# Self scores of two attention layers: the attention vector as the stationary operand, four node blocks in one product

## The chip, the cores and the metric

The kernel runs on one core of one Trainium2 chip. The metric is the device time of one execution in microseconds (us), as the median of several runs. Lower is better.

## The reference, cut to what matters

The program is a graph network of six layers over 6250 nodes with 128 features and 100,000 edges. The first two layers are attention layers (GATv2), in which every node also has an edge to itself:

```python
def gatv2_layer(x, Wl, bl, Wr, br, att, Wres, bias, src, dst):
    xl = x @ Wl.T + bl
    xr = x @ Wr.T + br
    m = jax.nn.leaky_relu(xl[src] + xr[dst], 0.2)
    e = m @ att
    emax = jax.ops.segment_max(e, dst, num_segments=N)
    ex = jnp.exp(e - emax[dst])
    denom = jax.ops.segment_sum(ex, dst, num_segments=N)
    alpha = ex / denom[dst]
    out = jax.ops.segment_sum(alpha[:, None] * xl[src], dst, num_segments=N)
    return out + x @ Wres.T + bias
loops = jnp.arange(N)                      # every node is its own neighbour too
src = jnp.concatenate([edge_index[0], loops])
dst = jnp.concatenate([edge_index[1], loops])
```

For the edge of a node to itself, `e` is the self score: leaky_relu(x (Wl + Wr)^T + bl + br) times `att`, one number for each node and layer. The change is about how these numbers are made.

## The kernel before, in words

Nodes are padded to 49 windows of 128; 49 windows are 7 batches (`NBATCH`) of 7 windows (`BATCH`). Edges are sorted by target node and lie in 832 tiles of 128 edges; four tiles make a group, so a sweep over the edges has 208 groups. For each attention layer there is a stage over nodes (`attention_nodes`, L559) that makes `xl` and keeps the transposed node features `hT` in SBUF, and then a stage over edges (`attention_sweep`, L729). The engines of a stage run their own instruction lists and meet at semaphores; a stage begins on all engines when the one before has ended on all. The order within each engine is written out by hand (`run_batches` for batches, `run_groups` for groups of edges; a number in front of a step is its lag in batches or groups).

`attention_sweep` begins with three pieces of work over nodes, before the groups:

- `right_b` (PE, L876) and `right_taken` (DVE, L941): `xr` for 7 batches; DVE adds the bias, SP stores it (L811).
- `both_b` (PE, L883): for each batch, two fp32 products with the summed weights as the stationary side, one of 512 moving columns (windows 0 to 3) and one of 384 (windows 4 to 6). Each fp32 product is two PE instructions. They go to PSUM banks 4 and 5, or 6 and 7, by turns. `biased_b` (ACT, L827) adds the bias, `own_leaky_b` (DVE, L950) makes the leaky ReLU in `own_leaky`, features on partitions and nodes along the free axis.
- `own_b` (PE, L892) and `own_taken` (DVE, L956): the self scores. `own_b` makes seven products for a batch, with `own_leaky` of one window as the stationary side (128x128) and the attention vector as one moving column; the result has the nodes on the partitions, which is how `self_score` is read later (L543). `own_taken` copies seven columns from PSUM.

PE's order over the batches is both 0, both 1, own 0, both 2, own 1, ..., both 6, own 5, own 6, because `run_batches([(0, both_b), (1, own_b)])` (L901) gives own a lag of one. DVE's order is leaky 0, leaky 1, taken 0, leaky 2, taken 1 and so on (L963). `both_b(b)` waits for `own_taken(b - 2)` (L884), because it writes the same banks; here "taken" is counted by `s_own_taken`. In what follows this piece of work (both, biased, leaky, own, taken) is called the self-score phase.

After the phase DVE sets three buffers (L965 to L967), copies the attention vector over all 128 columns of `att_all` (L969), and starts on the groups with `hot_g` (L1003). PE waits for all of it (`s_init`, `s_own_taken`, L902 to L904) and starts on the groups with `z_g` (L906). The groups need rows of `xl` that POOL gathers with indirect DMAs, four for each group (`gather_rows`, L500). POOL starts on them at once when the stage begins, and has a ring of 8 groups (`UNROLL`); the gather for group g waits until `total_g(g - 8)` on PE (L930, `s_total`) has read the slot. SP loads `xr` rows and lists of targets for each group (L815).

Of the kernel before, what the change touches and what calls it, by code (L numbers as in the profile page):

```python
# [19 lines left out]
P = 128  # L20
# [13 lines left out]
BATCH = 7  # L34
# [9 lines left out]
ALU = mybir.AluOpType  # L44
ACT = mybir.ActivationFunctionType
AX = mybir.AxisListType
# [3 lines left out]
def wait(eng, sem, value):  # L50

    if isinstance(value, int) and value <= 0:
        return
    eng.wait_ge(sem, value)


def uses(q, r, ring):

    return r * (UNROLL // ring) + q // ring


def run_groups(eng, groups, stages):

    last = max(lag for entry in stages for lag, _ in (entry if isinstance(entry, list) else [entry]))

    def step(place):

        for entry in stages:  # L70
            if isinstance(entry, list):
                for j in range(GROUP):
                    for lag, f in entry:
                        if place(lag):
                            f(*place(lag), j)
            elif place(entry[0]):
                entry[1](*place(entry[0]))

    def peeled(g):
        step(lambda lag: (g - lag, (g - lag) % UNROLL, (g - lag) // UNROLL) if 0 <= g - lag < groups else None)  # L80

    head = 2 * UNROLL
    for g in range(head):
        peeled(g)
    with eng.Fori(head // UNROLL, groups // UNROLL) as r:
        for q in range(UNROLL):
            step(lambda lag: (r * UNROLL + (q - lag), (q - lag) % UNROLL, r + (q - lag) // UNROLL))
    for g in range(groups, groups + last):
        peeled(g)


def run_batches(stages):

    for step in range(NBATCH + max(lag for lag, _ in stages)):
        for lag, f in stages:
            if 0 <= step - lag < NBATCH:
                f(step - lag)
# [23 lines left out]
def bcast_mid(ap, n):  # L121

    return ap.unsqueeze(1).to_broadcast([ap.shape[0], n, ap.shape[1]])
# [605 lines left out]
def attention_sweep(nc, t, layer):  # L729
# [7 lines left out]
    with nc.cleanup_on_exit(), ExitStack() as ctx:  # L737
        def sem(name):
            return nc.alloc_semaphore(f"as{layer}" + "_" + name)

        def sb(name, shape, dt=F32):
            return ctx.enter_context(nc.sbuf_tensor(f"as{layer}_" + name, shape, dt))
# [7 lines left out]
        att_all = sb("att_all", [P, P])  # L750
# [10 lines left out]
        own_leaky = sb("own_leaky", [P, 2, BATCH, P])  # L761
        banks = ctx.enter_context(nc.psum_tensor(f"as{layer}_banks", [P, 8, 512], F32))
# [10 lines left out]
        s_own_leaky = sem("s_own_leaky")  # L773
        s_own = sem("s_own")
        s_own_taken = sem("s_own_taken")
        s_init = sem("s_init")
        s_pace = sem("s_pace")
        s_gathered = [sem(f"s_gathered{q}") for q in range(UNROLL)]
# [18 lines left out]
        def half(bank, c):  # L797

            n = 4 if c == 0 else 3
            return banks[:, bank + c, 0:n * P], slice(4 * c, 4 * c + n)  # L800

        with nc.Block() as block:
            @block.gpsimd
            def _(pool):
                gather_rows(pool, t, groups, t.xl[layer], D, rows, s_total, s_gathered)
# [68 lines left out]
            @block.tensor  # L874
            def _(pe):
                def right_b(b):  # L876
                    wait(pe, s_right_taken, b - 1)
                    for w in range(BATCH):
                        last = pe.matmul(banks[:, 2 * (b % 2) + w // 4, (w % 4) * P:(w % 4 + 1) * P], t.hT[:, b * BATCH + w, :],
                                         t.att_wt[layer][:, 1, :], start=True, stop=True)  # L880
                    last.then_inc(s_right, 1)

                def both_b(b):  # L883
                    wait(pe, s_own_taken, b - 1)  # L884
                    for c in range(2):
                        out, windows = half(4 + 2 * (b % 2), c)
                        last = pe.matmul(out, t.att_wsum[layer][:, :],
                                         t.hT[:, b * BATCH + windows.start:b * BATCH + windows.stop, :].rearrange("p w n -> p (w n)"),
                                         start=True, stop=True)
                    last.then_inc(s_both, 1)  # L890

                def own_b(b):  # L892
                    pe.wait_ge(s_own_leaky, b + 1)
                    for w in range(BATCH):
                        last = pe.matmul(banks[:, 5 + 2 * (b % 2), 3 * P + w:3 * P + w + 1], own_leaky[:, b % 2, w, :],
                                         t.att_cols[layer][:, 2:3], start=True, stop=True)
                    last.then_inc(s_own, 1)

                for b in range(NBATCH):
                    right_b(b)  # L900
                run_batches([(0, both_b), (1, own_b)])  # L901
                pe.wait_ge(s_init, 2)  # L902
                pe.wait_ge(s_right_taken, NBATCH)
                pe.wait_ge(s_own_taken, NBATCH)  # L904

                def z_g(g, q, r):  # L906
                    wait(pe, s_gathered[q], 16 * GROUP * (r + 1))
                    wait(pe, s_window[q % 4], 16 * (GROUP + 1) * (uses(q, r, 4) + 1))
                    wait(pe, s_hot, g + 1)
                    wait(pe, s_leaky, g - 1)  # L910
                    for j in range(GROUP):
                        out = z[:, q % 2, j * P:(j + 1) * P]
                        pe.matmul(out, rows[:, q, j, 0:D], t.ident[:, :], start=True, stop=False, skip_group_check=True)  # L913
                        last = pe.matmul(out, xr[:, q % 4, j, :], hot_t[:, q % 4, j, :], start=False, stop=True, skip_group_check=True)  # L914
                    last.then_inc(s_z, 1)

                def score_g(g, q, r):
                    wait(pe, s_leaky, g + 1)
                    wait(pe, s_tmax, g - 1)
                    pe.matmul(score[:, q % 2].rearrange("p j e -> p (j e)"), att_all[:, :], leaky[:, q % 2, :],  # L920
                              start=True, stop=True).then_inc(s_score, 1)

                def turn_g(g, q, r):
                    wait(pe, s_exps, g + 1)
                    wait(pe, s_weight, g - 1)
                    for j in range(GROUP):
                        last = pe.transpose(turned[:, q % 2, j, :], weight_t[:, q % 2, j, :], t.ident[:, :])
                    last.then_inc(s_turned, 1)

                def total_g(g, q, r):  # L930
                    wait(pe, s_weight, g + 1)
                    wait(pe, s_acc, GROUP * g)
                    for j in range(GROUP):
                        last = pe.matmul(total[:, j // 2, (j % 2) * C:(j % 2 + 1) * C], weight[:, q % 2, j, :], rows[:, q, j, :],  # L934
                                         start=True, stop=True)
                    last.then_inc(s_total, 1)
                run_groups(pe, groups, [(1, z_g), (4, turn_g), (2, score_g), (5, total_g)])

            @block.vector
            def _(dve):  # L940
# [8 lines left out]

                def own_leaky_b(b):  # L950
                    dve.wait_ge(s_biased, b + 1)
                    wait(dve, s_own, b - 1)
                    dve.scalar_tensor_tensor(out=own_leaky[:, b % 2], in0=biased[:, b % 2], scalar=0.2, in1=biased[:, b % 2],
                                             op0=ALU.mult, op1=ALU.max).then_inc(s_own_leaky, 1)

                def own_taken(b):  # L956
                    dve.wait_ge(s_own, b + 1)
                    dve.tensor_copy(t.self_score[layer][:, b * BATCH:(b + 1) * BATCH],
                                    banks[:, 5 + 2 * (b % 2), 3 * P:3 * P + BATCH]).then_inc(s_own_taken, 1)

                for b in range(NBATCH):
                    right_taken(b)
                run_batches([(0, own_leaky_b), (1, own_taken)])  # L963

                dve.memset(rows[:, :, :, D:], 1.0)  # L965
                dve.memset(run_max[:, 0:1], -BIG)
                dve.memset(acc[:, 3, GROUP - 1, 0:C], 0.0).then_inc(s_init, 1)  # L967
                dve.wait_ge(s_init, 1)
                dve.tensor_copy(att_all[:, :], t.att_cols[layer][:, 2:3].to_broadcast([P, P])).then_inc(s_init, 1)  # L969

                def leaky_g(g, q, r):
                    wait(dve, s_relu, g + 1)
# [1503 lines left out]
```

## Time and profile before

| | |
|---|---|
| time, median of 3 runs | 6136.23 us (6131.18 to 6136.6) |
| time of the profiled execution | 6138.07 us |
| span of the profiled execution (first to last instruction) | 6136.3 us |
| mean granted TensorE clock | 0.875 of full |
| busy: PE, DVE, POOL, ACT | 74%, 68%, 68%, 43% of the span |
| self-score phase of layer 1, from first `both` product to `hot_g` | 236.5 to 273.7 us |
| self-score phase of layer 2, the same | 1400.6 to 1439.1 us |

The two phases together are some 76 us of 6136. Busy shares are means over all stages, so they say little of this phase; what counts there is which wait ends last. PE is the engine of the matmuls; its weight loads (PEld) are shown apart and overlap with it. A row of the timeline that says x4 or x14 is a merged run of instructions of one line, and its length is from the start of the first to the end of the last. DVE instructions of one run may begin shortly before the one ahead has ended. Matmul ends are modelled.

### The profile page before, as it was taken

The page shows a single profiled execution, that of the slowest core. Times are in us where ns is not written, and L with a number is a line of the kernel's source. Part 1 is how long each engine was busy: PE and PEld are TensorE (multiplying, and loading weights), DVE is VectorE, ACT ScalarE, POOL GpSimd, SP SyncE. Part 2 cuts the span into 40 slices and gives each one's busy share as a digit, 9 for nine tenths or more (in the row PEclk, how much of TensorE's full clock was granted, in tenths as well). Part 3 has the DMA queues.
Part 4 walks back from the last instruction along what each step waited for, and adds up shares of the span by engine and source line. Part 5 has one row for each costly group of instructions (what it writes and reads, how often), then busy time and mean ns, then how long its engine had stood idle before and what let it go on. Part 6 is the DMA issues. An engine that isn't in the chain of part 4 may idle for free. (4 is left out here: it accounts for less than half of the span.)

```text
span 6136.3 us, 137016 instructions
## 1 busy us (share of the span) xinstructions
PE 4566.6 (74%) x27964; PEld 3686.4 (60%) x27964; DVE 4155.8 (68%) x15471; ACT 2649.5 (43%) x7433; POOL 4201.2 (68%) x4750
## 2 busy tenths in 40 slices
PE   1788888868888888589999987999999844444443
PEld 0577777767777777467777765666666533333332
DVE  5377777765777777479999984877777644444444
ACT  0266666634666666412222225888888610000003
POOL 1377777745777777377777764777777667777774
PEclk9799999988999999799999998999999965555556
DMA  4487787866777787489999872555555535555552
GB/s 124 127 193 184 183 184 184 183 149 158 185 183 183 184 184 183 136 205 222 215 211 210 209 189 78 159 154 153 154 151 153 153 94 105 106 106 105 106 106 68
DMA packets 1321267, 969.32 MB, mean 158 GB/s; under 512 B 176533, under 2 KB 1250263, under 8 KB 1320901
## 3 DMA queue, kind: packets, MB, share of 16 engines
q1 hardware_dynamic: 747253, 443.66, 27.9%
q0 software_dynamic: 139056, 288.54, 21.8%
q10 hardware_dynamic: 434800, 235.47, 15.6%
q14 instruction: 115, 0.94, 0.1%
q8 instruction: 43, 0.70, 0.0%
HBM read 601.69 MB, written 374.60 MB: 159 GB/s over the span
## 5 line engine op out<-in xcount | busy, mean ns | idle before, releaser
L507 POOL DMA_INDIRECT as_rows<-xl,src x1664 | 1587.7, 954 | 648.4 <-issue 505.1
L507 POOL DMA_INDIRECT es_rows<-sv,src x832 | 817.1, 982 | 253.5 <-issue 251.7
L507 POOL DMA_INDIRECT ms_rows<-ha,src x832 | 796.8, 958 | 273.6 <-issue 251.6
L507 POOL DMA_INDIRECT ns_rows<-xd,src x832 | 790.3, 950 | 263.3 <-issue 253.2
L913 PE MATMUL as_banks<-ident,as_rows 128*128 128x128 f32 x3328 | 677.2, 285 | 315.5 <-DMA as_rows<-xl,src 304.6
L2213 PE MATMUL ns_total<-ns_rows,ns_pick 128*128 128x129 f32 x1664 | 429.9, 439 | 637.8 <-DMA ns_rows<-xd,src 606.8
L2213 PEld LDWEIGHTS ns_total<-ns_rows,ns_pick 128*128 128x128 f32 x1664 | 372.7, 329 | 695.0 <-DVE ns_pick L2225 459.0
L913 PEld LDWEIGHTS as_banks<-ident,as_rows 128*128 128x128 f32 x3328 | 507.5, 192 | 381.5 <-issue 374.5
L914 PE MATMUL as_banks<-as_hot_t,as_xr 128*128 128x128 f32 x3328 | 648.1, 277 | 0.0
L2225 DVE TENSOR_SCALAR ns_pick<-iota_f,dstrel 128x128 f32<-128x128 f32 x832 | 261.7, 315 | 564.3 <-PE ns_total L2213 564.3
L974 DVE SCALAR_TENSOR_TENSOR as_leaky<-as_banks,as_leaky 128x512 f32<-128x512 f32 x416 | 287.5, 691 | 474.2 <-ACT as_leaky L852 442.8
L852 ACT ACTIVATE as_leaky<-as_banks 128x512 f32<-128x512 f32 x416 | 248.4, 597 | 808.2 <-PE as_banks L914 770.8
L1015 DVE SCALAR_TENSOR_TENSOR as_acc<-as_acc,as_rescale,as_banks 128x129 f32<-128x129 f32 x1664 | 578.9, 348 | 17.7 <-PE as_banks L934 10.4
L934 PEld LDWEIGHTS as_banks<-as_rows,as_weight 128*128 128x128 f32 x3328 | 438.1, 192 | 209.2 <-issue 199.5
L1974 DVE SCALAR_TENSOR_TENSOR es_acc<-es_acc,same,es_total 128x256 f32<-128x256 f32 x832 | 393.7, 473 | 213.6 <-PE es_total L1918 212.7
L870 ACT ACTIVATE as_weight_t<-as_masked,as_minus_max 128x128 f32<-128x128 f32 x1664 | 527.7, 396 | 0.0
L914 PEld LDWEIGHTS as_banks<-as_hot_t,as_xr 128*128 128x128 f32 x3328 | 509.6, 193 | 0.0
L2368 ACT ACTIVATE nn_scaled<-x3b,nn_acc 128x128 f32<-128x128 f32 x49 | 15.1, 398 | 1066.5 <-DMA nn_acc<-slab_norm 1066.5
L934 PE MATMUL as_banks<-as_rows,as_weight 128*128 128x129 f32 x3328 | 441.5, 275 | 10.9 <-DVE as_acc L1015 10.9
L920 PE MATMUL as_banks<-as_leaky,as_att_all 128*128 128x512 f32 x832 | 426.8, 595 | 0.0
L982 DVE CUSTOM_DVE_ANT_0 as_masked<-as_banks,as_masked 128x128 f32<-128x128 f32 x1664 | 384.5, 287 | 60.2 <-PE as_banks L920 53.4
L1376 ACT ACTIVATE ms_hidden<-ms_banks 128x512 f32<-128x512 f32 x208 | 124.2, 597 | 667.0 <-PE ms_banks L1412 600.9
(362 smaller groups left out, 10758.5 us busy)
## 6 DMA issues: line engine op xcount, KB each, us to landing
slab_att<-as_acc ACTq DMA_DIRECT2D x416, 260.0 KB
as_xr<-xr SPq DMA_DIRECT2D x1664, 64.0 KB
slab_equi<-es_acc SPq DMA_DIRECT2D x208, 512.0 KB
slab_max<-ms_acc ACTq DMA_DIRECT2D x208, 258.0 KB
slab_norm<-ns_acc SPq DMA_DIRECT2D x208, 258.0 KB
as_dst_row<-dst_rows SPq DMA_DIRECT2D x416, 128.0 KB
ms_hb<-hb SPq DMA_DIRECT2D x832, 64.0 KB
as_rows<-xl,src POOLq DMA_INDIRECT x1664
```

What stands on the lines that cost most here:

```text
L507: pool.indirect_dma_start(out=rows[:, q, j, 0:width], out_offset=None, in_=table, in_offset=bass.IndirectOffsetOnAxis(ap=t.src[:, n:n + 1] ...
L870: last = act.activation(weight_t[:, q % 2, j, :], masked[:, q % 2, j, :], ACT.Exp, bias=minus_max[:, q % 4, j:j + 1])
L913: pe.matmul(out, rows[:, q, j, 0:D], t.ident[:, :], start=True, stop=False, skip_group_check=True)
L914: last = pe.matmul(out, xr[:, q % 4, j, :], hot_t[:, q % 4, j, :], start=False, stop=True, skip_group_check=True)
L920: pe.matmul(score[:, q % 2].rearrange("p j e -> p (j e)"), att_all[:, :], leaky[:, q % 2, :], start=True, stop=True).then_inc(s_score, 1)
L934: last = pe.matmul(total[:, j // 2, (j % 2) * C:(j % 2 + 1) * C], weight[:, q % 2, j, :], rows[:, q, j, :], start=True, stop=True)
L974: dve.scalar_tensor_tensor(out=leaky[:, q % 2, :], in0=z[:, q % 2, :], scalar=0.2, in1=leaky[:, q % 2, :], op0=ALU.mult, op1=ALU.add).then ...
L982: last = dve.tensor_tensor_reduce(masked[:, q % 2, j, :], score[:, q % 2, j, :], masked[:, q % 2, j, :], 1.0, -BIG, ALU.add, ALU.max, tile ...
L1015: dve.scalar_tensor_tensor(out=acc[:, q % 4, j, 0:C], in0=before, scalar=rescale[:, q % 4, j:j + 1], in1=total[:, j // 2, (j % 2) * C:(j % ...
L1974: dve.scalar_tensor_tensor(out=acc[:, q % 4, j, :], in0=before, scalar=t.same[:, bass.ds(g * GROUP + j, 1)], in1=total[:, j, :], op0=ALU.m ...
L2213: last = pe.matmul(total[:, q % 2, j // 2, (j % 2) * C:(j % 2 + 1) * C], pick[:, q % 2, j, :], rows[:, q, j, :], start=True, stop=True)
L2225: dve.tensor_scalar(pick[:, q % 2, j, :], t.iota_f[:, :], t.dstrel[:, bass.ds(g * GROUP + j, 1)], None, ALU.is_equal).then_inc(s_pick, 1)
```

## The change

In both attention layers:

- `own_b` makes two products for a batch instead of seven. The stationary side is now `att_all` (the attention vector in all 128 columns), the moving side is `own_leaky` of four windows at once (512 columns) and of the other three (384). Every partition of the result holds the scores of all nodes of these windows, in the whole of the two banks that `both_b` of the same batch used.
- `own_taken` now picks each node's own score: two DVE multiplications of the PSUM banks with the identity matrix (512 and 384 columns), written over `own_leaky`, and after them a DVE reduction of 128 x 7 x 128 to 128 x 7. `s_own_taken` is counted at the end of the multiplications; a new semaphore `s_own_score` is counted at the end of the reduction, and `own_leaky_b` waits for that.
- The copy to `att_all` moves from the end of the phase to DVE's first instruction of the stage, and PE waits for it before the first `both`. After the three buffers DVE waits for its own semaphore.

```diff
--- before.py
+++ after.py
@@ -773,6 +773,7 @@
         s_own_leaky = sem("s_own_leaky")
         s_own = sem("s_own")
         s_own_taken = sem("s_own_taken")
+        s_own_score = sem("s_own_score")
         s_init = sem("s_init")
         s_pace = sem("s_pace")
         s_gathered = [sem(f"s_gathered{q}") for q in range(UNROLL)]
@@ -891,13 +892,14 @@
 
                 def own_b(b):
                     pe.wait_ge(s_own_leaky, b + 1)
-                    for w in range(BATCH):
-                        last = pe.matmul(banks[:, 5 + 2 * (b % 2), 3 * P + w:3 * P + w + 1], own_leaky[:, b % 2, w, :],
-                                         t.att_cols[layer][:, 2:3], start=True, stop=True)
+                    for c in range(2):
+                        out, windows = half(4 + 2 * (b % 2), c)
+                        last = pe.matmul(out, att_all[:, :], own_leaky[:, b % 2, windows, :].rearrange("p w n -> p (w n)"), start=True, stop=True)
                     last.then_inc(s_own, 1)
 
                 for b in range(NBATCH):
                     right_b(b)
+                pe.wait_ge(s_init, 1)
                 run_batches([(0, both_b), (1, own_b)])
                 pe.wait_ge(s_init, 2)
                 pe.wait_ge(s_right_taken, NBATCH)
@@ -949,15 +951,21 @@
 
                 def own_leaky_b(b):
                     dve.wait_ge(s_biased, b + 1)
-                    wait(dve, s_own, b - 1)
+                    wait(dve, s_own_score, b - 1)
                     dve.scalar_tensor_tensor(out=own_leaky[:, b % 2], in0=biased[:, b % 2], scalar=0.2, in1=biased[:, b % 2],
                                              op0=ALU.mult, op1=ALU.max).then_inc(s_own_leaky, 1)
 
                 def own_taken(b):
                     dve.wait_ge(s_own, b + 1)
-                    dve.tensor_copy(t.self_score[layer][:, b * BATCH:(b + 1) * BATCH],
-                                    banks[:, 5 + 2 * (b % 2), 3 * P:3 * P + BATCH]).then_inc(s_own_taken, 1)
-
+                    for c in range(2):
+                        source, windows = half(4 + 2 * (b % 2), c)
+                        last = dve.tensor_tensor(own_leaky[:, b % 2, windows, :], source.rearrange("p (w n) -> p w n", n=P),
+                                                 bcast_mid(t.ident[:, :], windows.stop - windows.start), ALU.mult)
+                    last.then_inc(s_own_taken, 1)
+                    dve.wait_ge(s_own_taken, b + 1)
+                    dve.tensor_reduce(t.self_score[layer][:, b * BATCH:(b + 1) * BATCH], own_leaky[:, b % 2], AX.X, ALU.add).then_inc(s_own_score, 1)
+
+                dve.tensor_copy(att_all[:, :], t.att_cols[layer][:, 2:3].to_broadcast([P, P])).then_inc(s_init, 1)
                 for b in range(NBATCH):
                     right_taken(b)
                 run_batches([(0, own_leaky_b), (1, own_taken)])
@@ -965,8 +973,7 @@
                 dve.memset(rows[:, :, :, D:], 1.0)
                 dve.memset(run_max[:, 0:1], -BIG)
                 dve.memset(acc[:, 3, GROUP - 1, 0:C], 0.0).then_inc(s_init, 1)
-                dve.wait_ge(s_init, 1)
-                dve.tensor_copy(att_all[:, :], t.att_cols[layer][:, 2:3].to_broadcast([P, P])).then_inc(s_init, 1)
+                dve.wait_ge(s_init, 2)
 
                 def leaky_g(g, q, r):
                     wait(dve, s_relu, g + 1)
```

## Rows read from the trace of the kernel before

**Rows 1.** The page, section 5: the gathers of both attention sweeps.

```profile
L507 POOL DMA_INDIRECT as_rows<-xl,src x1664 | 1587.7, 954 | 648.4 <-issue 505.1
```

**Rows 2.** Waits, first sweep (300 to 1300 us): total us, times, longest.

```profile
POOL as_rows L507 <- issue: 241.4, 792, 0.3
...
PE as_banks L913 <- DMA as_rows<-xl,src: 151.7, 169, 2.1
```

**Rows 3.** Timeline of POOL: start us, us, instruction, [idle before <- releaser].

```profile
291.21 0.94 POOL L507 DMA_INDIRECT as_rows<-xl,src  x1 [24.81 <-PE as_banks L934]
...
1457.62 0.94 POOL L507 DMA_INDIRECT as_rows<-xl,src  x1 [26.90 <-PE as_banks L934]
```

**Rows 4.** Timeline of all engines, first layer, full clock.

```profile
230.44 1.16 DVE L946 TENSOR_TENSOR as_out_r<-as_banks,att_bias 128x512 f32<-128x512 f32 x2 [0.41 <-PE as_banks L879]
...
240.54 1.72 PE L895 MATMUL as_banks<-att_cols,as_own_leaky 128*128 128x1 f32 x14 [0.87 <-DVE as_own_leaky L953]
...
242.52 1.77 PE L887 MATMUL as_banks<-hT,att_wsum 128*128 128x512 f32 x4 [0.26 <-DVE self_score L958]
...
244.33 1.16 ACT L832 ACTIVATE as_biased<-as_banks,att_bsum 128x512 f32<-128x512 f32 x2 [3.46 <-PE as_banks L887]
...
245.52 1.09 DVE L953 SCALAR_TENSOR_TENSOR as_own_leaky<-as_biased 128x896 f32<-128x896 f32 x1 [3.06 <-ACT as_biased L832]
...
246.53 0.16 DVE L958 COPY self_score<-as_banks 128x7 f32<-128x7 f32 x1
```

**Rows 5.** Timeline of all engines, first layer, half clock.

```profile
252.27 3.35 PE L887 MATMUL as_banks<-hT,att_wsum 128*128 128x512 f32 x4 [0.26 <-DVE self_score L958]
...
255.41 2.99 PE L895 MATMUL as_banks<-att_cols,as_own_leaky 128*128 128x1 f32 x14
...
255.66 1.16 ACT L832 ACTIVATE as_biased<-as_banks,att_bsum 128x512 f32<-128x512 f32 x2 [5.23 <-PE as_banks L887]
...
258.44 0.17 DVE L958 COPY self_score<-as_banks 128x7 f32<-128x7 f32 x1 [0.49 <-PE as_banks L895]
```

**Rows 6.** Timeline, start and end of the phase, both layers.

```profile
273.16 0.17 DVE L958 COPY self_score<-as_banks 128x7 f32<-128x7 f32 x1 [2.42 <-PE as_banks L895]
...
273.55 0.23 DVE L969 COPY as_att_all<-att_cols 128x128 f32<-128x128 f32 x1
...
273.69 0.88 DVE L1007 TENSOR_SCALAR as_hot_t<-as_dst_row,iota_p 128x512 f32<-128x512 bf16 x2
...
274.32 0.76 PE L913 MATMUL as_banks<-ident,as_rows 128*128 128x128 f32 x2 [1.20 <-DVE as_hot_t L1007]
...
1400.63 3.17 PE L887 MATMUL as_banks<-hT,att_wsum 128*128 128x512 f32 x8
...
1439.06 0.88 DVE L1007 TENSOR_SCALAR as_hot_t<-as_dst_row,iota_p 128x512 f32<-128x512 bf16 x2
```

**Rows 7.** Windows: us, busy us PE, PEld, DVE, ACT, POOL, PEclk, DMA.

```profile
198.00:222.00 24.00, 14.79 (x119) 13.41 (x119) 6.93 (x12) 5.39 (x12) 0.00 (x0) 1.00 0.43 134
...
244.00:248.00 4.00, 3.00 (x18) 2.27 (x17) 1.17 (x2) 1.16 (x2) 3.08 (x4) 0.96 0.30 81
...
252.00:256.00 4.00, 3.74 (x9) 2.10 (x8) 0.17 (x1) 0.34 (x1) 3.09 (x4) 0.50 0.59 154
...
275.00:278.00 3.00, 3.00 (x16) 3.00 (x15) 0.00 (x0) 0.00 (x0) 0.00 (x0) 0.50 0.00 0
...
1444.00:1448.00 4.00, 4.00 (x25) 3.52 (x24) 2.04 (x6) 1.71 (x4) 0.00 (x0) 0.78 0.24 66
```

**Rows 8.** Timeline, sweeps' first matmuls where they run at full clock.

```profile
278.56 0.39 PE L913 MATMUL as_banks<-ident,as_rows 128*128 128x128 f32 x2
...
1445.77 0.39 PE L913 MATMUL as_banks<-ident,as_rows 128*128 128x128 f32 x2
```

**Rows 9.** Groups of DVE by form: count | busy us, mean ns | idle.

```profile
L1453 DVE TENSOR_REDUCE ms_degree<-ms_hot_t 128x4 f32<-128x512 f32 x208 | 142.7, 686 | 9.3
...
L2338 DVE TENSOR_TENSOR nn_prod_in<-nn_acc,hT 128x896 f32<-128x896 f32 x7 | 7.6, 1092 | 4.9 <-DMA nn_acc<-slab_norm 4.9
```

## The prediction

> **What bounds the kernel now.** I read the page first, then the waits of one sweep, then the timeline of POOL, and only then the self-score phase itself. The page puts 1664 gathers of 954 ns in the two attention sweeps, with 505 us of "issue" idle before them [rows 1]. In the waits of the first sweep, POOL's gathers wait 792 times for nothing but issue, 0.3 us each, while PE waits 169 times for a gather [rows 2]. So a sweep is a chain of gathers, 1.25 us each (0.94 and 0.31), with PE behind it. The reader is to see next that this chain is broken only near its start: POOL fills its ring of 8 groups and then stands still for 24.81 us in layer 1 and 26.90 us in layer 2, until `total_g(0)` on PE (L934) frees the first slot [rows 3]. From then on POOL hardly waits again. Whatever moves the end of that stall moves the rest of the layer by the same amount, until the stall itself is used up, which needs 24.8 us. The self-score phase stands right ahead of it: `z_g(0)` begins when the phase and DVE's first `hot_g` are done (274.32 us, 0.63 after `hot_g` began at 273.69 [rows 6]), and POOL is released 16.9 us later. So I measure the phase from its first `both` to the start of `hot_g`: 236.50 to 273.69 (37.2 us, the first in the table of the profile) and 1400.63 to 1439.06 (38.4 us) [rows 6]. All that the change can touch is these 76 us and the TensorE clock around them.
>
> **What closes a batch before.** At full clock [rows 4]: both of a batch starts at 242.52, ACT's bias at 244.33 (+1.81), DVE's leaky at 245.52 (+1.19), taken at 246.53 (+1.01), which lasts 0.16, and 0.05 later the next both may start. That is 4.22 us a batch, and own is not in it: it runs beside ACT and DVE. At half clock [rows 5]: both at 252.27, own at 255.41 (+3.14), taken at 258.44 (+3.03), 0.17 and 0.05 to the next both: 6.39 us a batch, a chain of PE alone apart from the copy. The windows show the clock 1.00 or nearly so until 248 us and 0.50 after it [rows 7], so two batches of the phase go at the first pace and most others at the second.
>
> **The change, part by part.**
>
> *PE.* A batch drops 14 one-column instructions with 14 weight loads and adds 4 with 4 loads, of the same form as both. At full clock own took 1.72 us and both takes 1.77 [rows 4]; at half clock 2.99 and 3.35 [rows 5]. So at equal clock PE gains nothing and loses up to 0.36 us. Counted to the start of the engine that waits, the new own costs 1.81 at full clock (242.52 to 244.33) and 3.39 at half (252.27 to 255.66).
>
> *DVE.* The copy of 7 columns (0.16) becomes two multiplications from PSUM, of 512 and 384 columns. L946 is that very form and takes 1.16 for the pair [rows 4], so +1.00 us, and it stands in the path at either clock, because the next both waits for it. The reduction comes after it. The nearest rows are a reduction of 512 elements at 686 ns and a two-input operation of 896 elements at 1092 ns [rows 9]. They bound it: 0.69 below, and 686 x 896/512 = 1.20 above. I take 1.10, near the second row, and 0.05 for the wait on its own multiplications. Behind it in DVE's queue is the leaky of the next batch, which cannot start before both + 3.00 us; the reduction ends at both + 1.10. So it is covered by 1.9 us in every batch but the last one, where it delays the three memsets and `hot_g`. If that cover were gone, it would cost 1.1 a batch. The new wait of leaky on `s_own_score` is for an instruction of the same queue that is already over.
>
> [...]
>
> *The copy to `att_all`* (0.23 us) leaves the end, where it held `hot_g` back by 0.14 (273.55 to 273.69 [rows 6]). Its new place is ahead of DVE's first bias addition, while PE does 98 matmuls of `right_b`, which hide it; PE's new wait for it is queued behind those, so nobody waits. The instruction's price without that cover would be its 0.23. POOL's and SP's lists do not change, and no DMA is moved.
>
> **Sum at full clock throughout.** A batch takes 1.81 + 1.19 + 1.01 + 1.16 + 0.05 = 5.22 us, against 4.22 before at full clock but 6.39 at half. In layer 1: own 0 starts at 240.54 as before; taken 0 at 242.35; both 2 at 243.56; four cycles later both 6 at 264.44; leaky 6 at 267.44; taken 5 at 268.45, its multiplications to 269.61, its reduction to 270.76. Own 6 starts at 268.58 and is done at 270.39, so it is not late. Taken 6 runs to 271.92, its reduction to 273.07, and `hot_g` follows after the 0.22 that lies between the end of the old copy (273.33) and the start of L969, so at 273.29: 0.40 earlier than before. In layer 2 the same length from 1400.63 gives 1437.42 instead of 1439.06: 1.64 earlier, because that phase was slower before. Together -2.0 us.
>
> Will the clock hold? In the first phase it fell at 244 to 248 us [rows 7], when PE ran one wide block and one of single columns per 4.2 us. In the stage before it, PE was busy 14.79 of 24 us with 128-column products and the clock stood at 1.00 [rows 7]. The new pattern has 3.4 us of wide products in each 5.22 (65%, against 62% there) and an idle stretch of 1.8 us. So I forecast that it holds.
>
> **The first groups.** They ran at half clock from 274.32 to about 278.56 (4.2 us), and in layer 2 from 1439.7 (0.63 after `hot_g`, as in layer 1) to 1445.77 (6.1 us) [rows 6 to 8]. Half of such a stretch is lost time: 2.1 and 3.0 us; from `hot_g` to POOL's release it is 17.52 us in layer 1 and 18.56 in layer 2 [rows 3, 6], 1.0 more, as the two stretches would have it. After the change PE still stands idle for some 3.4 us ahead of them (270.4 to 273.9), so I do not expect them to start and stay at full clock. I take 4 us at half clock for each layer: a gain of 0.1 + 1.0 = 1.1. The bounds are 0 and 5.1.
>
> Sum: -2.0 - 1.1 = -3.1 us on the profiled 6138.07, that is 6135.0. This execution is 1.84 above the median of the three runs, so I predict 6133. Falls of the clock inside the phase would cost 7.74 - 5.22 = 2.5 us for each batch at half clock (3.14 + 3.39 + 1.16 + 0.05 = 7.74).
>
> **Rivals.**
>
> *A, the clock is lost as before, slower.* It falls at the third both and does not come back in the phase. Then both 3 starts at 248.78 and the cycles after it take 7.74: both 6 at 272.00, own 5 at 275.15, taken 5 at 278.54, own 6 at 278.30 and done at 281.7, multiplication, reduction and memsets 1.16 + 0.05 + 1.10 + 0.22, `hot_g` at 284.2. That is 10.5 later in layer 1 and, by the same length, 9.3 in layer 2: +19.8, or 6156. It makes the kernel slower from the second batch at half clock on ((2.0 + 1.1) / 2.5), and passes 0.2% from the sixth ((12.3 + 2.0) / 2.5). For it: the clock did fall in this phase, with PE 3.00 of 4 us busy [rows 7]. Against it: at half clock a batch would be 6.5 of 7.74 us of wide products, and wide products did bring the clock back before (1444 to 1448 us, 0.78 [rows 7]). [...]
>
> *B, the clock wavers.* It falls once or twice in each phase and returns with the next block. Two to four batches at half clock: +5.0 to +10.1, with -2.0 and no gain in the first groups +3.0 to +8.1, or 6139 to 6144. For it: the idle of 1.8 us in each batch is twice the 0.87 that PE stood before own 0 [rows 4].
>
> *C, the clock holds in the phase and in the first groups.* -2.0 - 5.1 = -7.1, or 6136.2 - 7.1 = 6129. Against it stands the idle stretch of 3.4 us.
>
> **Chances.** The forecast 0.65, B 0.17, C 0.08, A 0.07, something outside these 0.03. A difference of 0.2% is 12.3 us, about the least that a measurement tells from none. Only A passes it above; nothing in the phase can pass it below, since C is the most that it can give. So slower 0.08, same 0.89, faster 0.03. The range runs from C less half of the runs' spread of 5.4 (6126) to the upper end of B (6144), and 1 us over it.
>
> **What would show it.** Right: in the phase TensorE at full clock, both to both 5.2 us, PE idle before each both waiting for DVE's multiplication, `hot_g` 36.8 us after the first both in both layers, POOL's stalls 1 to 3 us shorter, all later stages unchanged but shifted. The step on the reduction is wrong if leaky waits for it. The step on the clock is wrong if own takes over 3 us; then the cycle is 7.7 and A or B holds. The whole is wrong if POOL's stall changes and the sweep's end does not follow.

## The result, and the profile after

The changed kernel is slower: 6141.26 us (6130.99 to 6155.42) against 6131.41 us (6121.36 to 6144.37), medians of 22 runs each. The ratio is 1.0014 with a 95% interval of 1.0008 to 1.0021, so 5 to 13 us. (Here and below the ratio is the one on record with its interval; the quotient of the two medians differs a little, here 1.0016.) A repetition on another chip gave 1.0013 (1.0004 to 1.0022). The time of 6141 lies inside the range and inside what rival B comes to (6139 to 6144), but that is luck: as the sections below show, what costs the time is in neither sum. The forecast was 3 us faster; the time of 6133 and the range of 6126 to 6145 were meant for a kernel that gains a little, and the sign is the other.

The profiled execution of the change has a span of 6137.3 us, only 1.0 above that of the profile before. Executions of either kernel differ by 20 us and more, so the comparison has to be made stage by stage. The page of the change, first its busy times and the TensorE clock by slices, then the queue that loads instructions (packets, MB, share), then the group of `total_g`:

```profile
PE 4582.4 (75%) x27824; PEld 3701.5 (60%) x27824; DVE 4182.6 (68%) x15499; ACT 2652.1 (43%) x7433; POOL 4196.5 (68%) x4750
...
PEclk9899999989999999799999997999999965555556
...
q14 instruction: 231, 1.89, 0.1%
...
L936 PE MATMUL as_banks<-as_rows,as_weight 128*128 128x129 f32 x3328 | 460.7, 283 | 108.9 <-DVE as_acc L1022 108.9
```

The same queue and the same group in the page before:

```profile
q14 instruction: 115, 0.94, 0.1%
...
L934 PE MATMUL as_banks<-as_rows,as_weight 128*128 128x129 f32 x3328 | 441.5, 275 | 10.9 <-DVE as_acc L1015 10.9
```

The instruction packets have doubled, and `total_g` on PE now waits 108.9 us for DVE's `acc_g`, where it waited 10.9. Neither is in the part of the program that was changed.

**The phase.** Timeline of the change, all engines, first layer:

```profile
246.24 1.77 PE L888 MATMUL as_banks<-hT,att_wsum 128*128 128x512 f32 x4 [1.94 <-DVE as_own_leaky L962]
...
247.85 1.67 PE L897 MATMUL as_banks<-as_own_leaky,as_att_all 128*128 128x512 f32 x4
...
248.05 1.16 ACT L833 ACTIVATE as_biased<-as_banks,att_bsum 128x512 f32<-128x512 f32 x2 [4.05 <-PE as_banks L888]
...
249.24 1.09 DVE L955 SCALAR_TENSOR_TENSOR as_own_leaky<-as_biased 128x896 f32<-128x896 f32 x1 [1.93 <-ACT as_biased L833]
...
250.25 1.15 DVE L962 TENSOR_TENSOR as_own_leaky<-as_banks,ident 128x512 f32<-128x512 f32 x2
...
251.43 1.09 DVE L966 TENSOR_REDUCE self_score<-as_own_leaky 128x7 f32<-128x896 f32 x1
...
251.45 2.78 PE L888 MATMUL as_banks<-hT,att_wsum 128*128 128x512 f32 x4 [1.94 <-DVE as_own_leaky L962]
...
257.68 1.77 PE L888 MATMUL as_banks<-hT,att_wsum 128*128 128x512 f32 x4 [1.25 <-DVE as_own_leaky L962]
...
271.57 0.88 DVE L1014 TENSOR_SCALAR as_hot_t<-as_dst_row,iota_p 128x512 f32<-128x512 bf16 x2
```

Both to both is 5.21 us (246.24 to 251.45), where 5.22 was forecast and [rows 4] had 4.22, [rows 5] 6.39. Every term can be read off: both to ACT 1.81, to leaky 1.19, to the multiplications 1.01, their 1.15 or so, then both. The reduction takes 1.09 and nobody waits for it. One batch took 6.23 (251.45 to 257.68): there the granted clock was 0.50 for a while (from 253 to 255 us; the mean from 251 to 258 is 0.76), and the block of both stretched from 1.77 to 2.78. In the second layer two batches took 6.48 and 6.32 (granted clock 0.50 from 1410 to 1412 us, 0.72 in the mean from 1425 to 1431). From the first both (233.97) to `hot_g` (271.57) it is 37.60 us in layer 1 (37.19 before [rows 6]), and 38.98 (1396.56 to 1435.54) in layer 2 (38.43 before). POOL is released here, and its last gather of the second sweep starts here:

```profile
288.80 0.94 POOL L507 DMA_INDIRECT as_rows<-xl,src  x1 [24.96 <-PE as_banks L936]
...
1452.76 0.94 POOL L507 DMA_INDIRECT as_rows<-xl,src  x1 [27.32 <-PE as_banks L936]
...
2461.43 0.94 POOL L507 DMA_INDIRECT as_rows<-xl,src  x1 [0.30 <-issue]
```

First both to release is 54.83 and 56.20 us, against 54.71 and 56.99 before [rows 3, 6]. The phase with its first groups is thus worth -0.7 us in these two profiles, and nothing there would explain a loss of 5 to 13 us. POOL's stalls are 24.96 and 27.32 us, not shorter than the 24.81 and 26.90 of [rows 3].

**The second sweep.** From release to last gather it took 1008.7 us (1452.76 to 2461.43); before it took 1004.0, from 1457.62 [rows 3] to this last gather:

```profile
2461.66 0.95 POOL L507 DMA_INDIRECT as_rows<-xl,src  x1 [0.30 <-issue]
```

The first sweep took 1002.0 us in the change and 1004.1 before. Waits from 1500 to 2400 us in the change (who waited for what: total us, times, longest):

```profile
PE as_banks L936 <- DVE as_acc L1022: 93.4, 22, 5.1
...
DVE as_leaky L981 <- issue: 83.0, 21, 4.6
...
DVE as_masked L989 <- issue: 63.8, 25, 3.6
...
POOL as_rows L507 <- PE as_banks L936: 7.4, 13, 1.2
```

The same lines of DVE before:

```profile
DVE as_leaky L974 <- issue: 16.8, 15, 1.3
...
DVE as_masked L982 <- issue: 1.1, 7, 0.2
```

"Issue" means that the engine waited for nothing that the profile shows. In the change DVE stands so for 147 us in 46 waits of 3 us each, about two for every 40 us, which is one round of its loop of 8 groups (24 rounds in each sweep, so 23 branches back). POOL, which waited 0.3 us for PE in this window before, waits 7.4. Timeline of DVE at the end of a round:

```profile
1614.02 0.48 DVE L1014 TENSOR_SCALAR as_hot_t<-as_dst_row,iota_p 128x512 f32<-128x512 bf16 x1
...
1618.23 0.69 DVE L981 SCALAR_TENSOR_TENSOR as_leaky<-as_banks,as_leaky 128x512 f32<-128x512 f32 x1 [3.73 <-issue]
...
1622.11 0.29 DVE L989 CUSTOM_DVE_ANT_0 as_masked<-as_banks,as_masked 128x128 f32<-128x128 f32 x1 [3.19 <-issue]
```

`hot_g` at 1614.02 is the last instruction of the round, and the trace has the branch back at 1613.95; for 3.73 us and then for 3.19 us nothing starts, though ACT's output for leaky was there from 1614.63 on. The packets of the instruction queue in the change, from 1613.5 to 1624 us, and then over the whole window of 1500 to 2400:

```profile
q14 instruction: 5, 0.04, 1.0%
...
q14 instruction: 117, 0.96, 0.3%
```

Before, the same window of 900 us has 10:

```profile
q14 instruction: 10, 0.08, 0.0%
```

Counted from branch to branch, the trace of the change has five packets more than before in each of the 23 rounds, 115 in all, and some four of them start within 10 us behind the branch.

Windows over each sweep of the change (us, busy us of PE, PEld, DVE, ACT, POOL, clock, DMA share, GB/s): the first is undisturbed, the second has a lower granted clock. The last row is the second window before.

```profile
320.00:1280.00 960.00, 811.44 (x5754) 689.01 (x5753) 700.35 (x3457) 585.36 (x1728) 726.57 (x766) 0.99 0.78 185
...
1500.00:2400.00 900.00, 770.76 (x5312) 667.55 (x5311) 644.31 (x3188) 543.36 (x1594) 679.25 (x713) 0.93 0.76 184
...
1500.00:2400.00 900.00, 756.63 (x5386) 642.00 (x5385) 656.65 (x3239) 547.72 (x1617) 681.63 (x717) 1.00 0.79 185
```

PE waits 93.4 us for DVE there, and I take the lower clock (0.93 against 1.00) for a consequence of that; no run separates the two.

### The profile page after: what moved, and what is told of

Its sections match the earlier page's. It is cut to its first block and busy times, and to the rows that moved or that the text cites. A ratio compares the mean times of both kernels' runs of the same rounds, so it can differ in the third digit from the quotient of the medians.

```text
span 6137.3 us, 136766 instructions
## 1 busy us (share of the span) xinstructions
PE 4582.4 (75%) x27824; PEld 3701.5 (60%) x27824; DVE 4182.6 (68%) x15499; ACT 2652.1 (43%) x7433; POOL 4196.5 (68%) x4750
## 5 line engine op out<-in xcount | busy, mean ns | idle before, releaser
L915 PEld LDWEIGHTS as_banks<-ident,as_rows 128*128 128x128 f32 x3328 | 525.7, 199 | 239.0 <-issue 228.9
L916 PE MATMUL as_banks<-as_hot_t,as_xr 128*128 128x128 f32 x3328 | 665.0, 283 | 0.0
L936 PEld LDWEIGHTS as_banks<-as_rows,as_weight 128*128 128x128 f32 x3328 | 451.2, 198 | 315.9 <-issue 187.8
L936 PE MATMUL as_banks<-as_rows,as_weight 128*128 128x129 f32 x3328 | 460.7, 283 | 108.9 <-DVE as_acc L1022 108.9
L916 PEld LDWEIGHTS as_banks<-as_hot_t,as_xr 128*128 128x128 f32 x3328 | 526.0, 199 | 0.0
```

## The experiments

Theory F: DVE's loop in the second sweep, which the change does not edit, has moved in DVE's instruction list, because 15 instructions were added to each layer's phase; at its new place its instructions are fetched anew in every round. Rival P: the phase costs it in most executions, since the clock wavers there.

In what follows a place is the number of DVE instructions ahead of the loop, counted as the traces record them, with the rounds of a loop counted once; between traces a count can differ by one. The loop has 269. The expectations of experiment 5 count in the built program instead, where 1595 is 1546, and 704 in the first sweep is 650. All edits of these experiments that move a loop put no-operations (28 ns each, from start to start in the trace of experiment 1) at the start of DVE's list in a stage, where DVE idles some 7 us before its first bias addition (7.42 and 7.31 in the kernel before).

**1. The change, its second loop moved by 16.**

```diff
+                if layer == 1:
+                    for _ in range(16):
+                        dve.engine_nop()
                 dve.tensor_copy(att_all[:, :], ...).then_inc(s_init, 1)
```

> The changed kernel with 16 no-operations added to DVE's list at the start of the second attention sweep stage, where DVE stands idle, so that DVE's loop over the groups begins 16 instructions later. Theory F (instruction fetch): in the changed kernel the 269 instructions of DVE's loop in the second sweep lie so that they are fetched anew in every round (231 instruction packets instead of 115 in the profile, DVE stalls of 3 to 4.6 us behind 'issue' about once per 40 us), and this is what costs the 8 us. Then here the packets are back near 115, the stalls are gone and the time is 0.9990 to 1.0002 of before (6 to 10 us under the change). Rival P (phase): the self-score phase itself is longer in most executions than in the profiled one, because the clock wavers. Then the time stays at 1.0010 to 1.0018 whatever the fetches do.

Measured 0.9999 (0.9990 to 1.0008): the loss is gone. The page's instruction queue, and the two DVE lines in the waits of the second sweep:

```profile
q14 instruction: 116, 0.95, 0.1%
...
DVE as_leaky L984 <- issue: 6.9, 7, 1.7
...
DVE as_masked L992 <- issue: 0.8, 5, 0.2
```

147 us of DVE stalls are down to 8, with the phase and PE's list left as they were (37.60 and 39.13 us to `hot_g`). The sweep took 1004.1 us.

**2. The kernel before, its second loop put where the change has it.**

```diff
+                if layer == 1:
+                    for _ in range(30):
+                        dve.engine_nop()
                 for b in range(NBATCH):
                     right_taken(b)
```

> The kernel before with 30 no-operations at the start of DVE's list of the second attention sweep stage: its loop of the second sweep now begins at the same place in the instruction list as in the changed kernel, and nothing else differs. Theory F: some 230 instruction packets, DVE stalls in each round of the second sweep, time 1.0008 to 1.0018 of before. Rival P: the 30 no-operations hide in DVE's idle time ahead of the bias additions, time 0.9995 to 1.0005.

Measured 1.0024 (1.0014 to 1.0035): slower, without any of the change's work, and by more than the 1.0018 that I expected at most. Page and waits of the second sweep:

```profile
q14 instruction: 231, 1.88, 0.1%
...
DVE as_leaky L977 <- issue: 87.2, 21, 5.5
...
DVE as_masked L985 <- issue: 70.8, 24, 4.4
...
POOL as_rows L507 <- PE as_banks L934: 18.8, 22, 2.4
```

The fetches and stalls are there, and here POOL, which bounds the sweep, waits 22 times for PE. The sweep took 1017.7 us.

**3. The control: 46 instead of 30.**

> Control for the run with 30: the kernel before with 46 no-operations at the same place, so more added work but the loop begins 16 instructions further. Theory F: about 115 instruction packets and 0.9995 to 1.0005 of before, so faster than with 30. A rival that the added instructions themselves cost time: slower than with 30. Rival P: same as before in both.

Measured 0.9994 (0.9985 to 1.0003), 115 packets, a sweep of 1003.4 us. More added instructions, no loss: it is the place, not the work. Rival P falls with these three: the loss goes with the phase unchanged, and comes without the change's phase.

**4. The change again**, on one chip with experiments 5 (its first kernel) and 8.

> The changed kernel again, beside the two runs below on one chip, since two kernels with the same fetches differed by more than expected (the change 1.0014 of before, the kernel before with 30 no-operations 1.0024). Theory F: 1.0008 to 1.0024, 231 instruction packets, and the second sweep, from POOL's release to its last gather, 4 to 14 us longer than the 1004 us of a sweep without fetches, differing from execution to execution. Rival P (the phase costs it): the second sweep is 1004 us and the phases are long.

Measured 1.0013 (1.0004 to 1.0022), 231 packets, second sweep 1006.3 us, phases of 37.60 and 39.11 us to `hot_g`. The phase repeats to within 0.2 us; the sweep does not.

**5. Which places are bad?** The kernel before with 35 no-operations in the first stage and 30 in the second.

> The kernel before with 35 no-operations at the start of DVE's list in the first attention sweep stage and 30 in the second: the loop of the first sweep begins at instruction 650 of DVE's list, which differs from the second sweep's bad place in the changed kernel (1546) by 7 x 128; the loop of the second sweep begins at 1581, a place like that of the kernel with 46 no-operations. [...] If the place counts modulo 256 (650 is 138 there, 1546 is 10), or if something about the second sweep alone is to blame: near 115 packets and 0.9995 to 1.0005.

Measured 0.9999 (0.9990 to 1.0008), 116 packets. No fetches at a place 7 x 128 from the fetched one in the program's own count; read by itself this spoke against a count modulo 128, or against the first sweep. Two more asked that:

> The kernel before with 163 no-operations (28 ns each, so 4.6 us, within the 7.4 us that DVE idles there) at the start of DVE's list in the first attention sweep stage: the loop of the first sweep begins at 778, the second at 1679. Of the loops run so far, the one at 1546 was fetched anew in each round; 1516, 1562, 1581, 1644 - 82 = 1562 and in the first sweep 615, 630 and 650 were not. 778 and 1546 differ by 3 x 256; 650 and 1546 by 7 x 128. [...] If something of the second sweep alone is to blame: 115 packets and 0.9995 to 1.0005.

> The kernel before with 158 no-operations at the start of DVE's list in the second attention sweep stage: its loop begins at 1674, which differs by 128 from the place in the changed kernel (1546). Modulo 256: about 115 instruction packets, no stalls by 'issue' over 3 us in the second sweep. Modulo 128: about 231 packets and the stalls.

The 163, at 3 x 256 from the fetched place in that count, gave 1.0003 (0.9994 to 1.0012) and 117 packets, no fetches; the 158, at 128 from it, gave 232 packets and DVE waits by issue of 83.4 and 24.3 us in the second sweep, so modulo 256 is wrong. (It was run once, 6125.55 us beside a median of 6126.0, too little for a verdict on its time; its second sweep took 1005.4 us.) The two answers fit together only after I had counted places in the traces instead of in the built program: some instructions of the program are two in the trace (L982 is `CUSTOM_DVE_ANT_0` and `DVE_READ_ACCUMULATOR2_ANT` there, 1664 of each), and the two counts are 54 apart at the first loop (704 and 650), 49 at the second (1595 and 1546). Places of the loops by the traces, with what was seen:

```
kernel                   first loop (mod 128)   second loop (mod 128)   fetched each round
before                   669 (29)               1565 (29)               none
change                   684 (44)               1595 (59)               second
change + 16              684 (44)               1611 (75)               none
before + 30 in 2nd       669 (29)               1595 (59)               second
before + 46 in 2nd       669 (29)               1611 (75)               none
before + 158 in 2nd      669 (29)               1723 (59)               second
before + 35, 30          704 (64)               1630 (94)               none
before + 163 in 1st      832 (64)               1728 (64)               none
```

**6. The first loop on 59 as well.** The kernel before with 30 no-operations in the first stage alone brings the loops to 699 and 1595.

> The kernel before with 30 no-operations at the start of DVE's list in the first attention sweep stage and none in the second. Why: counted by the instructions that the traces record on DVE (some of the program's are two there), the loops stand at 669 and 1565 in the kernel before, and the two that were fetched anew at 1595 and 1723, both 59 modulo 128; the two runs that put the first sweep's loop on 650 and 778 of the program's own count really had it on 704 and 832, 64 modulo 128. Here the loops come to 699 and 1595, both 59. Theory F with places modulo 128: fetches in both sweeps, some 340 to 350 instruction packets, DVE stalls of 3 to 5 us per round in both, each sweep 1005 to 1018 us from POOL's release to its last gather, time 1.0018 to 1.0050 of before. If the second sweep alone is to blame: 231 packets, the first sweep 1001 to 1004 us, 1.0008 to 1.0024.

Measured 1.0023 (1.0014 to 1.0031). Its page, and the two DVE lines in the waits of the first sweep (320 to 1280 us):

```profile
q14 instruction: 346, 2.83, 0.2%
...
DVE as_leaky L977 <- issue: 87.8, 22, 4.7
...
DVE as_masked L985 <- issue: 59.6, 29, 4.0
```

The pages have 115, 231 and 346 packets for none, one and two loops fetched (before, the change, this kernel): 115 or 116 more for each, 5 for each of the 23 branches back. The first sweep's window of 960 us has 126 packets here and 12 before. The sweeps took 1012.6 and 1009.3 us, where the kernel before took 1004.1 and 1004.0. So both sweeps do it. The three places at which the loop was fetched, 699, 1595 and 1723, are 7 x 128 and 128 apart, and 59 modulo 128; at 29, 44, 64, 75 and 94 it was not fetched. This fits a count modulo 128; a count modulo 64 or 32 would part the same places, one modulo 16 would not (59 and 75 are both 11), and one modulo 256 would need two bad places (59 and 187). The nearest places on either side that were not fetched are 44 and 64; between them only 59 was run. A packet is 8 KB (2.83 MB in 346).

The traces also say where DVE stands still. In each of the 23 rounds of every fetched sweep the two stalls are at the same two places: before the first instruction behind the branch, and three recorded instructions later, between leaky and masked (4.3 to 4.5 us and 3.5 to 3.9 in the mean, against 0.2 and 0.7 in a sweep without fetches). Why a loop at 59 is fetched again and one at 64 is not, no run shows.

**7. The wait that the phase needs not have.** The change with the scores in PSUM banks 0 to 3, so that both of a batch waits for ACT two batches before (and no more for DVE). It also moves DVE's three memsets ahead of the phase (some 0.2 us less between it and `hot_g`), and has 32 no-operations in the second stage, which put its loop on 1625 (89 modulo 128, and 116 packets: none fetched). The lines on the banks:

```diff
 def both_b(b):
-    wait(pe, s_own_taken, b - 1)
+    wait(pe, s_biased, b - 1)
...
 def own_b(b):
     pe.wait_ge(s_own_leaky, b + 1)
+    wait(pe, s_own_taken, b - 1)
+    wait(pe, s_right_taken, NBATCH)
     for c in range(2):
-        out, windows = half(4 + 2 * (b % 2), c)
+        out, windows = half(2 * (b % 2), c)
```

> The changed kernel with the scores of a batch written to PSUM banks 0 to 3 (free by then) instead of over the banks of both, so that both of a batch waits for ACT's bias of two batches before and no longer for DVE's multiplications; the three memsets of DVE ahead of the phase; and 32 no-operations in DVE's list at the start of the second stage, to move the loop. From the trace of the change: a batch then costs what its busiest engine needs, PE 1.6 + 1.67 = 3.3 us at full clock or DVE 1.09 + 1.16 + 1.09 = 3.3, instead of 5.2. Phase 37.6 us to 24 to 27 us, POOL's stall shorter by 10 to 13 us in each layer, in all 20 to 26 us: 0.9955 to 0.9970 of before if theory F holds, 0.9970 to 0.9985 if rival P holds. If the sweep gives it back later, over 0.999.

Measured 0.9962 (0.9948 to 0.9976), 6121.24 us beside 6139.47 of before on its chip (their quotient is 0.9970): faster than both kernels. Timeline of PE, then of DVE, then POOL's release in the first layer:

```profile
245.15 1.67 PE L888 MATMUL as_banks<-hT,att_wsum 128*128 128x512 f32 x4
...
246.66 1.67 PE L899 MATMUL as_banks<-as_own_leaky,as_att_all 128*128 128x512 f32 x4
...
248.16 1.67 PE L888 MATMUL as_banks<-hT,att_wsum 128*128 128x512 f32 x4
...
248.43 1.09 DVE L956 SCALAR_TENSOR_TENSOR as_own_leaky<-as_biased 128x896 f32<-128x896 f32 x1
...
249.44 1.15 DVE L963 TENSOR_TENSOR as_own_leaky<-as_banks,ident 128x512 f32<-128x512 f32 x2
...
250.62 1.09 DVE L967 TENSOR_REDUCE self_score<-as_own_leaky 128x7 f32<-128x896 f32 x1
...
251.81 1.09 DVE L956 SCALAR_TENSOR_TENSOR as_own_leaky<-as_biased 128x896 f32<-128x896 f32 x1
...
281.21 0.95 POOL L507 DMA_INDIRECT as_rows<-xl,src  x1 [13.02 <-PE as_banks L937]
```

A batch takes 3.38 us (248.43 to 251.81), bounded by DVE, whose instructions fill 3.33 of them; the phase takes 27.47 us to `hot_g` in both layers. POOL's stall is 13.0 us where [rows 3] had 24.8, and the sweeps keep their length (1003.8 and 1003.1 us), so nothing is given back later.

**8. The same for the kernel before**, with its seven one-column products.

> The kernel before with its seven one-column products per batch, but their results in PSUM banks 0 to 3, so that both of a batch waits only for ACT's bias of two batches before, as in the run with the changed products in those banks (which took 0.9962 of before). DVE's list keeps its length and its loops their places. If the clock behaves as before (half from the third batch on), a batch costs PE 3.14 + 2.99 = 6.1 us instead of 6.4, and the phases end 1 to 3 us earlier: 0.9990 to 1.0000. If the one-column products keep up because PE no longer idles (full clock, 3.3 us a batch), it is as good as the other: 0.9955 to 0.9970, and then the wide products had no part in that gain.

Measured 0.9964 (0.9952 to 0.9976), 6107.15 us beside 6129.8 of before on its chip. Timeline of PE, and one window of it:

```profile
247.48 1.75 PE L887 MATMUL as_banks<-hT,att_wsum 128*128 128x512 f32 x4
...
249.07 1.62 PE L897 MATMUL as_banks<-att_cols,as_own_leaky 128*128 128x1 f32 x14
...
250.55 1.75 PE L887 MATMUL as_banks<-hT,att_wsum 128*128 128x512 f32 x4
...
248.00:252.00 4.00, 4.00 (x22) 2.89 (x21) 1.73 (x4) 1.16 (x2) 3.39 (x3) 1.00 0.57 148
```

A batch takes 3.07 us at full clock, though every second block is of single columns; the phase takes 25.76 and 25.64 us to `hot_g`. I had put the fall of the clock before the change down to these columns. That was wrong: with the wait gone the clock held with them (1.00 in each window of 4 us from 236 to 256; 0.69 from 256 to 260, where PE stood 0.92 us before its last block of columns). (PE's idle time went with the wait and its busy share rose to 4.00 of 4 us; which of the two holds the clock, this does not tell.) The wide products had no part in this gain, and cost 1.7 to 1.8 us of each phase, as DVE has 3.3 us of work in a batch with them (1.09, 1.15, 1.09) and 1.3 without (1.09, 0.16).

## Why the prediction was wrong

- **The step that failed** is that "all that the change can touch is these 76 us and the TensorE clock around them", and so "all later stages unchanged but shifted". The second sweep was not unchanged. The prediction counted what the added instructions cost where they stand, and priced the moved copy and the waits, but not that the longer list moves the loops behind it (from 669 and 1565 to 684 and 1595). This term, put at nothing, has a sign and a size of its own: about +7 us for a fetched sweep (six such sweeps took 1005.4 to 1017.7 us, mean 1010.0; seven second sweeps without fetches 1001.4 to 1004.1, mean 1003.2), which lies in the measured 5 to 13. Experiments 1 and 2 show it in both directions.
- **The phase at full clock**: right. 5.22 us a batch forecast, 5.21 measured; the reduction hidden in all batches but the last, 1.10 forecast, 1.09 measured, no longer than the leaky of as many elements beside it; the evacuation (DVE's multiplications out of PSUM), 1.15 us, on the path of each batch.
- **The clock in the phase**: wrong. I forecast that it holds. It fell to 0.50 (253 to 255 us, 1410 to 1412 us, and in part of 1425 to 1431) for part of one batch in the first layer and of two in the second, three in all, as rival B has it (two to four). But such a batch cost 1.0 to 1.3 us and not 2.5, since only a part of it ran at half clock; the term was mis-sized too, in the other direction. So B was right on the clock, and the time inside its span is still luck: it comes from the sweep. The phases came out 0.4 and 0.6 longer instead of 0.4 and 1.6 shorter.
- **The first groups**: 1.1 us forecast; `hot_g` to release went from 17.52 and 18.56 to 17.23 and 17.22, so 1.6.
- **Phase and first groups together**: -3.1 forecast. Against the one profile before it is -0.7. The seven profiles of the kernel before and its variants with no-operations have 54.5 to 55.9 us from first both to release in layer 1 and 54.5 to 57.0 in layer 2, means 54.75 and 55.99; the change's three profiles have means of 54.83 and 56.21, so +0.3. The gain of 1.6 in layer 2 did not come although its starting value was usual: five of the seven phases took 38.4 to 38.9 us there (two took 36.1 and 36.2), and the change's 39.0 to 39.1, with the clock down in two batches. Experiment 1, without the fetches, gives 0.9999 (0.9990 to 1.0008): no change that can be told, and a gain of 3 us is not excluded by it.
- **Rival A**, the slower side, was the wrong mechanism: its condition, a clock at half for the rest of the phase, never arose. The evacuation, 1.15 us where it was 0.16, did not decide the time. The rival is right only in that PE gained nothing: own takes 1.67 to 1.77 us at full clock where it took 1.72.
- **The chain argument** held: POOL bounds the sweep (679.25 us busy and 213.5 us of issue in the 900 of the change's second window), and its release moved with the phase. Experiments 7 and 8 show it at full size: from first both to release it took 44.0 to 44.7 us, 10 to 12 less than the means above, and the sweeps kept their length.

Open: the kernel before with 30 no-operations lost more (1.0024) than the change (1.0014) and as much as the kernel with both loops fetched (1.0023). The intervals overlap, and a fetched sweep took 1005 to 1018 us in different executions. In the traces the longest one, 1017.7 us, also has the longest stalls (193 us of such gaps over the sweep, 179 to 185 in the five others) and the longest waits of POOL for PE (18.8 us; 7.4, 2.4 and 1.2 in the second sweeps of 1008.7, 1006.3 and 1005.4 us). Why one fetch takes longer than another I did not find. No place between 44 and 64 but 59 was run. That the packets serve DVE's list is told by their coming and going with the place of DVE's loop, five in each round; no record names the engine.

## What to carry to other kernels

Here 15 more instructions in each layer's phase moved DVE's second loop from 1565 to 1595, and the instruction packets went from 115 to 231. So after an edit that lengthens an engine's instruction list, compare the packets of the instruction queue in the two profiles, and look for "issue" waits of microseconds once per round, before the edited lines are blamed or praised. If they differ, some no-operations where that engine idles (16 here) show what the edit itself is worth. And where a producer waits for a consumer only because two results share a bank, other banks may be worth more than a cheaper product: here 0.36% (0.9964, experiment 8) against no change that can be told (0.9999, experiment 1).

## What the runs showed of the hardware that I had not expected

- The DVE loop of 269 instructions was fetched anew in each round at the places 699, 1595 and 1723 (59 modulo 128) and in no round at 29, 44, 64, 75, 89 and 94 modulo 128. A fetched sweep has 5 more packets of 8 KB in each round, and two stalls of 4.3 to 4.5 and 3.5 to 3.9 us in the mean, at the same two instructions in every round.
- 147 us of DVE stalls in the change's second sweep, bounded by POOL, came with 1008.7 us where it was 1004.0; over the six fetched sweeps the cost is some 7 us. I take the ring of 8 groups to absorb the rest; no run changed the ring.
- One-column products with their weight loads ran at a granted clock of 1.00 from 236 to 256 us in experiment 8, where PE was busy 4.00 of each 4 us from 240 on; with the wait in place, the same products ran at 0.50 in each window of 3 us from 249 to 267 us of the kernel before ([rows 5, 7] have a part of them).
